# Delta stage of a decoder kernel: the decay matrix from broadcast rows of gate sums, without TensorE

## The chip, the cores and the metric

One Trainium2 chip, one program on all 8 cores. Each core computes 64 of the 512 positions of every batch row at the end; most of the work ahead of that is done by every core for all positions. The metric is the device time of the slowest core in microseconds.

## The reference

A decoder of two layers; the change lies in the second layer's attention, a gated delta rule with 16 heads of 128 features over 4 sequences of 512 tokens:

```python
beta = jax.nn.sigmoid(hidden_states @ W_b)
g = -jnp.exp(A_log) * jax.nn.softplus(hidden_states @ W_a + dt_bias)
def step(S, inp):
    q_t, k_t, v_t, g_t, b_t = inp
    S = S * jnp.exp(g_t)[..., None, None]
    kv_mem = jnp.einsum('bhk,bhkv->bhv', k_t, S)
    delta = (v_t - kv_mem) * b_t[..., None]
    S = S + jnp.einsum('bhk,bhv->bhkv', k_t, delta)
    o_t = jnp.einsum('bhk,bhkv->bhv', q_t, S)
    return (S, o_t)
```

In chunks of 128 tokens this becomes matrices. One of them is the decay from token j to token i of a chunk, exp(sum of g over the tokens between them) for j before i. That matrix is what the change computes in another way.

## The kernel before, in words

`delta_attention` runs as five programs, one for each engine, that meet only in semaphores. A *head* is one of 16; for each there are 4 sequences, taken in two *pairs* (`PAIRS = 32`, `S = 2` sequences side by side, `C = 4` chunks each). `at(i, s)` gives head and sequence of pair i. All engines walk the same loop of 36 iterations `it`, and in each of them work on three pairs at once: pair `a = it` is projected, convolved and turned (`project`, `turn_k`, `gram`, `turn_v`), pair `n = it - 3` is inverted (`off_left`, `off_both`, and on VectorE `turned_inverse`, `double5`, `decayed_left`, `double6`), pair `r = it - 4` is scanned over its chunks (`weigh`, `grow`, `recall`, `outputs`). The order in each iteration is written out by hand (TensorE from L1566, ScalarE from L1765, VectorE from L2048).

Between gram and inversion lies GpSimd's `solve` (L1836): for each head, so for two pairs together, it inverts the 32x32 diagonal blocks by 31 outer products and 31 subtractions, which depend on each other. SP carries the data: `grams_of` stores the diagonal blocks of `n_t` to DRAM (L1306), `blocks_of` loads them as `da_blocks_in` (L1315), `inverses_of` stores the result (L1323), `inverse_of` loads it into `da_u` (L1333). In an odd iteration SP first waits for the solve, stores and loads the inverse of the even pair, then waits for VectorE's second `n_t` of this iteration (L1302) and issues `grams_of` and `blocks_of` for the next solve. VectorE's `turned_inverse` (L1962) waits for `da_u`, TensorE's `off_left` at level 5 (L1470) for its result. VectorE's next steps stand behind it in program order, up to the second `scaled_gram` (L1950) of the iteration, which writes that `n_t`.

The decay matrix now: GpSimd's `decays` (L1834) multiplies the mask "up to" with each token's gate into `gm`, two products of 128x512 a pair, behind the solve of the pair's head. TensorE's `decays(n, s)` (L1455) multiplies that with the mask "after", which sums the gates between two tokens, into `side_bank`, and adds -30000 in the last chunk's own 64 columns where the key comes after the query (L1457, bf16). `decays(n, 0)` stands ahead of `grow` 1, `decays(n, 1)` behind `recall` 3. ScalarE's `expo` (L1706) takes the exponential of `side_bank` into `d_t[s]`. VectorE multiplies with `d_t` in `decayed_left` (L1982), `double6` (L1988, L1990) and `end_invert` (L2000, `p_t`). `side_bank` also holds the results of `outputs`, the scores and the norms, so `decays` waits for their readers. Ahead of the loop `decay_sums` (L1387 on TensorE, L1649 on ScalarE) makes the sums of gates of all chunks.

## Time and profile before

| | |
|---|---|
| runs shown, us | 2313.62, 2348.92, 2433.51 (median 2348.92) |
| the profiled execution, us | 2314.92 |
| its span on the slowest core (core 2), us | 2313.4 |
| spans of the eight cores, us | 2295.0 to 2313.4 |
| mean granted clock of the eight | 0.911 to 0.919 |
| busy on core 2, share of the span | TensorE 82%, VectorE 61%, ScalarE 46%, GpSimd 38% |
| the delta stage's loop on core 2 | about 919 to 2138 us |

The profile is one execution. Its own time is 1.5 us more than its span, and it agrees with the lowest of the three runs. The granted clock is TensorE's, as a share of 2.4 GHz.

### The profile page before, as it was taken

How to read it: one execution, taken by the hardware profiler on the slowest of the kernel's cores; microseconds unless marked ns; L12 is line 12 of the kernel's file. 1: busy time of each engine (PE TensorE's matmuls, PEld its weight loads, DVE VectorE, ACT ScalarE, POOL GpSimd, SP SyncE). 2: the span in 40 equal slices, each digit the busy share in tenths (PEclk: the TensorE clock that was granted, in tenths of full speed). 3: DMA queues.
4: the chain of work that ended last, by engine and by line, in shares of the span. 5: the costliest groups of instructions: out<-in, count | busy, mean ns of one | idle time of the engine just before them, and what ended most of it. 6: DMA issues, size and time to landing. Idle time of an engine off the chain costs nothing. (4 is left out here: it accounts for less than half of the span.)

```text
span 2313.4 us, 41553 instructions; the slowest of 8 cores (2295.0 to 2313.4 us)
## 1 busy us (share of the span) xinstructions
PE 1890.8 (82%) x11750; PEld 1134.1 (49%) x11750; DVE 1401.7 (61%) x2878; ACT 1072.0 (46%) x2612; POOL 882.0 (38%) x1240
## 2 busy tenths in 40 slices
PE   6999968888266665868999989999999998967775
PEld 3444434434133333445665656665656666545452
DVE  0554456776466773656776777766777666743235
ACT  1111137666456654545555555655556555532111
POOL 1101101111256552156645466554665455651000
PEclk9999989988687887989999999999999999977887
DMA  7000042100000001110111101111011110002900
GB/s 207 19 19 0 0 147 72 38 28 14 18 1 1 1 1 50 28 26 22 36 33 35 36 13 37 32 36 38 11 38 31 36 38 13 18 10 83 259 1 9
DMA packets 107597, 88.69 MB, mean 38 GB/s; under 512 B 76912, under 2 KB 86256, under 8 KB 104048
## 3 DMA queue, kind: packets, MB, share of 16 engines
q1 hardware_dynamic: 105648, 76.32, 12.2%
q10 hardware_dynamic: 1728, 9.71, 1.4%
q8 instruction: 104, 1.70, 0.3%
q14 instruction: 117, 0.96, 0.1%
HBM read 76.55 MB, written 8.91 MB: 37 GB/s over the span
## 5 line engine op out<-in xcount | busy, mean ns | idle before, releaser
L1408 PE MATMUL bank<-da_x_t,da_weights 128*128 128x512 f32 x1024 | 502.2, 616 | 2.0 <-ACT da_decay_end L1654 1.4
L1852 POOL TENSOR_TENSOR da_outer_product<-da_blocks_in,da_blocks_inv 64x31 f32<-64x31 f32 (+15 forms) x496 | 273.1, 551 | 274.6 <-DMA da_blocks_in<-da_grams 204.6
L1856 POOL TENSOR_TENSOR da_blocks_inv<-da_blocks_inv,da_outer_product 64x31 f32<-64x31 f32 (+15 forms) x496 | 273.5, 551 | 72.0 <-POOL da_outer_product L1852 1.5
L1408 PEld LDWEIGHTS bank<-da_x_t,da_weights 128*128 128x128 f32 x1024 | 181.4, 196 | 148.6 <-issue 146.2
L1919 DVE SCALAR_TENSOR_TENSOR da_k_feat<-bank,da_taps,da_k_feat 128x511 f32<-128x511 f32 (+2 forms) x192 | 143.4, 747 | 29.0 <-ACT da_k_feat L1663 15.2
L1919 DVE SCALAR_TENSOR_TENSOR da_v_feat<-bank,da_taps,da_v_feat 128x511 f32<-128x511 f32 (+2 forms) x192 | 143.0, 745 | 19.1 <-ACT da_v_feat L1663 4.9
L1834 POOL TENSOR_TENSOR da_gm<-squares,da_g_log 128x512 f32<-128x512 f32 x64 | 66.2, 1044 | 196.1 <-PE bank L1457 195.8
L1455 PE MATMUL bank<-da_gm,squares 128*128 128x512 f32 x128 | 74.9, 670 | 76.9 <-POOL da_gm L1834 76.8
L852 PE MATMUL bank<-w_tern,tf_xq_t 128*128 128x352 bf16 x512 | 103.5, 361 | 39.0 <-DVE tf_h L1038 38.7
L529 ACT ACTIVATE xa_probs<-bank,xa_neg_max 128x512 f32<-128x512 f32 x128 | 87.0, 685 | 77.4 <-DVE xa_neg_max L613 74.7
L613 DVE TENSOR_REDUCE xa_neg_max<-bank 128x1 f32<-128x512 f32 x128 | 82.3, 685 | 62.7 <-PE bank L450 62.6
L1719 ACT ACTIVATE da_rest<-bank,da_scales 128x128 f32<-128x128 f32 x192 | 61.3, 370 | 118.3 <-PE bank L1507 117.7
L429 POOL TENSOR_TENSOR x_tok<-x_tok,xa_mixed 128x512 f32<-128x512 f32 x16 | 20.3, 1268 | 227.0 <-DVE xa_mixed L634 227.0
L460 PE MATMUL bank<-squares,xa_probs 128*128 128x128 f32 x512 | 75.0, 291 | 36.0 <-DVE xa_probs_t L625 30.6
L2032 DVE SCALAR_TENSOR_TENSOR da_state<-da_state,da_decay_end,bank 128x128 f32<-128x128 f32 x128 | 40.2, 344 | 104.6 <-PE bank L1513 103.3
L460 PEld LDWEIGHTS bank<-squares,xa_probs 128*128 128x128 f32 x512 | 58.2, 147 | 89.6 <-issue 89.6
L1675 ACT ACTIVATE da_k_tok<-bank 128x512 f32<-128x512 f32 x64 | 38.2, 597 | 137.8 <-PE bank L1418 137.8
L813 POOL TENSOR_SCALAR tf_h<-tf_h 128x1408 f32<-128x1408 f32 x16 | 79.0, 4937 | 52.8 <-ACT tf_h L945 52.1
L280 POOL TENSOR_TENSOR la_q_t<-la_q_relu,la_decay_row 128x512 f32<-128x512 f32 x16 | 20.7, 1303 | 205.3 <-ACT la_q_relu L239 91.0
L1513 PEld LDWEIGHTS bank<-da_rest,da_k_tok 128*128 128x128 f32 x384 | 60.4, 210 | 77.0 <-issue 76.4
L852 PEld LDWEIGHTS bank<-w_tern,tf_xq_t 128*128 128x128 bf16 x512 | 53.1, 110 | 85.3 <-issue 53.7
L1513 PE MATMUL bank<-da_rest,da_k_tok 128*128 128x128 f32 x384 | 73.0, 316 | 24.5 <-ACT da_rest L1719 23.4
(343 smaller groups left out, 4303.9 us busy)
## 6 DMA issues: line engine op xcount, KB each, us to landing
da_weights<-qkvz_dram SPq DMA_DIRECT2D x16, 1024.0 KB, 5.1
raw<-gate_t_dram ACTq DMA_DIRECT2D x4, 1408.0 KB, 15.1
la_x_t<-x_t_dram SPq DMA_DIRECT2D x4, 1024.0 KB, 10.6
x_tok<-x_dram SPq DMA_DIRECT2D x1, 4096.0 KB, 30.8
xa_ctx_tok<-ctx_dram SPq DMA_DIRECT2D x16, 256.0 KB, 3.0
xa_ctx_t<-ctx_tiles_dram SPq DMA_DIRECT2D x16, 256.0 KB, 2.7
da_grams<-x_tok SPq DMA_DIRECT2D x128, 32.0 KB, 1.6
da_blocks_in<-da_grams SPq DMA_DIRECT2D x16, 256.0 KB, 3.6
```

The costliest lines, as they stand in the source:

```text
L460: mm = pe.transpose(turn_bank[g][:, j * P:(j + 1) * P], probs[t % 2][:, g, j, n * P:(n + 1) * P], ident)
L529: act.activation(probs[t % 2][:, g, j, :], score_bank(j, g)[:, :], ACT.Exp, bias=neg_max[t % 2][:, j, g:g + 1], accum_out=total[t % 2][:, ...
L613: dve.tensor_reduce(neg_max[t % 2][:, j, g:g + 1], score_bank(j, g)[:, :], AX.X, ALU.max, negate=True) \
L813: pool.tensor_scalar(h[i % 2][s][:, :], h[i % 2][s][:, :], ROUND - 128.0, ROUND + 127.0, ALU.max, ALU.min) \
L852: mm = pe.matmul(psum[k % 2 * 2 + up][:, 0:CHUNK], xq_t[s][:, c, :], gate_w(c, up, k), start=c == 0, stop=c == KT - 1)
L1408: mm = pe.matmul(project_bank[s][:, :], weights[h % 2][:, c, K + n, :], x_t[:, c, b, :], start=c == 0, stop=c == KT - 1)
L1455: pe.matmul(side_bank[:, :], squares[:, C_AFTER, :], gm[s][:, :, :].rearrange("p c n -> p (c n)"), start=True, stop=False)
L1513: pe.matmul(first[s], k_tok[i % TOKENS][:, s, c, :], rest[s][:, :], start=True, stop=True) \
L1834: pool.tensor_tensor(gm[s][:, :, :], squares[:, C_UPTO, :].unsqueeze(1).to_broadcast([P, C, P]), wide(chunks_of(i, s, g_log), P), ALU.mult ...
L1852: pool.tensor_tensor(product, blocks_in[:, 0:j, j:j + 1].to_broadcast(shape), blocks_inv[:, j:j + 1, j:Z0].to_broadcast(shape), ALU.mult) \
L1856: pool.tensor_tensor(blocks_inv[:, 0:j, j:Z0], blocks_inv[:, 0:j, j:Z0], product, ALU.subtract) \
L1919: dve.scalar_tensor_tensor(conv[:, k:SEQ], project_bank[s][:, 0:SEQ - k], taps[:, h, (K + n) * TAPS + 3 - k:(K + n) * TAPS + 4 - k], conv[ ...
```

## The change

The gate sums inside a chunk (`cum`) are kept, turned so that a tile and head is a row of 128 tokens, and stored to DRAM. For each pair SP broadcasts the rows of its 8 tiles to all partitions of `diff[i % 2]` (1024 runs of 512 bytes, 512 KB). GpSimd subtracts each token's own sum (a column) and takes the minimum with 0, one instruction a chunk, then adds the -30000 mask in the last chunk's own columns behind a wait for itself. ScalarE takes the exponential in place. `gm`, `d_t`, the two bf16 tiles and TensorE's `decays` are gone. The waits that `decays` made for the readers of `side_bank` stand ahead of `outputs` now.

```diff
+    sums_dram = nc.dram_tensor("da_decay_sums", (TILES, H, P), F32, kind="Internal").ap()
...
-            ident_b, notyet_b = sb("ident_b", [P, P], BF16), sb("notyet_b", [P, P], BF16)
+            cum = sb("cum", [P, TILES, H])
...
-            gm, d_t = two("gm", [P, C, P]), two("d_t", [P, C, P])
+            diff = [sb(f"diff{d}", [P, S, C, P]) for d in range(2)]
...
+            cum_rows = k_tok[4][:, 0, 0:2, :]
...
+            def d_t(i, s):
+                return diff[i % 2][:, s]
...
+                def rows_of(i):
+
+                    h, b = at(i, 0)
+                    sp.wait_ge(*dve_scores.now(i - 2, "p_t"))
+                    sp.wait_ge(rows_in, 32 + 16 * i)
+                    sp.dma_start(diff[i % 2][:, :, :, :].rearrange("p s c n -> p (s c) n"),
+                                 sums_dram[b * C:(b + S) * C, h, :].partition_broadcast(P)).then_inc(rows_in, 16)
...
+                sp.wait_ge(*act_pre.now(0, "cum_rows"))
+                for n in range(2):
+                    sp.dma_start(sums_dram[n * TILES // 2:(n + 1) * TILES // 2, :, :].rearrange("t h p -> (t h) p"), cum_rows[:, n, :]) \
+                        .then_inc(rows_in, 16)
+
                 for it in range(PAIRS + 2):
                     if it % 2 == 0 and 2 <= it // 2 + 1 < H:
                         weights_of(it // 2 + 1)
                     if it % 2 == 1 and has(it - 3):
                         inverses_of(it // 2 - 1)
                         inverse_of(it - 3)
+                    if has(it - 2):
+                        rows_of(it - 2)
                     if has(it):
                         grams_of(it)
...
+                def turn_sums():
+
+                    pe.wait_ge(*act_pre.now(0, "end"))
+                    for n in range(2):
+                        mm = pe.transpose(psum[5][:, n * P:(n + 1) * P],
+                                          cum[:, n * TILES // 2:(n + 1) * TILES // 2, :].rearrange("p c h -> p (c h)"), ident)
+                    mm.then_inc(*pe_pre.step("turn_cum"))
...
-                def decays(i, s):
...
-                    pe.matmul(side_bank[:, :], squares[:, C_AFTER, :], gm[s][:, :, :].rearrange("p c n -> p (c n)"),
-                              start=True, stop=False)
-                    pe.matmul(side_bank[:, C * P - OWN:C * P], ident_b[:, :], notyet_b[:, P - OWN:P], start=False, stop=True) \
-                        .then_inc(*pe_side.step(f"decay{s}"))
...
                 def queries(i):
-                    pe.wait_ge(*act_side.now(i, "decay1"))
...
                 def outputs(i):
-                    pe.wait_ge(*act_side.now(min(i + 1, PAIRS - 1), "decay1"))
                     pe.wait_ge(*dve_scores.now(i, "p_t"))
-                    pe.wait_ge(*dve_output.now(i - 1, "o"))
...
                         decay_sums()
-                        pe.wait_ge(*act_pre.now(0, "end"))
+                        turn_sums()
+                        pe.wait_ge(*act_pre.now(0, "cum_rows"))
...
-                    if has(n):
-                        decays(n, 0)
...
-                    if has(n):
-                        decays(n, 1)
...
                     products(1, 1, 2, 3)
+                    pe.wait_ge(*dve_output.now(r - 1, "o"))
+                    pe.wait_ge(*dve_scores.now(min(n, PAIRS) - 1, "p_t"))
+                    pe.wait_ge(*dve_query.now(min(it // 2, H) - 1, "norms"))
                     if has(r):
                         outputs(r)
...
+                                                 (cum[:, :, :], psum[4][:, 0:TILES * H], ACT.Copy, "cum"),
...
+                    act.wait_ge(*pe_pre.now(0, "turn_cum"))
+                    act.activation(cum_rows[:, :, :].rearrange("p n t -> p (n t)"), psum[5][:, 0:2 * P], ACT.Copy).then_inc(*act_pre.step("cum_rows"))
...
                 def expo(i, s):
-                    act.wait_ge(*pe_side.now(i, f"decay{s}"))
-                    act.wait_ge(*dve_scores.now(i - 1, "p_t"))
-                    act.activation(d_t[s][:, :, :], blocks(side_bank[:, :]), ACT.Exp).then_inc(*act_side.step(f"decay{s}"))
+                    act.wait_ge(*pool_decay.now(i, f"diff{s}"))
+                    act.activation(d_t(i, s), d_t(i, s), ACT.Exp).then_inc(*act_side.step(f"decay{s}"))
...
                 def decays(i):
+                    h, _ = at(i, 0)
+                    pool.wait_ge(rows_in, 32 + 16 * (i + 1))
                     for s in range(S):
-                        pool.wait_ge(*pe_side.now(i - 1, f"decay{s}"))
-                        pool.tensor_tensor(gm[s][:, :, :], squares[:, C_UPTO, :].unsqueeze(1).to_broadcast([P, C, P]),
-                                           wide(chunks_of(i, s, g_log), P), ALU.mult).then_inc(*pool_decay.step(f"gm{s}"))
+                        for c in range(C):
+                            did = pool.tensor_scalar(diff[i % 2][:, s, c, :], diff[i % 2][:, s, c, :], chunk_of(i, s, c, cum), 0.0,
+                                                     ALU.subtract, ALU.min)
+                        did.then_inc(*pool_decay.step(f"low{s}"))
+                        pool.wait_ge(*pool_decay.now(i, f"low{s}"))
+                        own = diff[i % 2][:, s, C - 1, P - OWN:P]
+                        pool.tensor_tensor(own, own, squares[:, C_NOTYET, P - OWN:P], ALU.add).then_inc(*pool_decay.step(f"diff{s}"))
```

## Rows read from the trace of the kernel before

**Rows 1.** Waits of thirteen heads, 1083 to 2014 us: total us, times, longest.
```profile
POOL da_outer_product L1852 <- DMA da_blocks_in<-da_grams: 131.6, 13, 12.0
...
PE bank L1455 <- POOL da_gm L1834: 43.6, 13, 6.0
...
DVE da_t L1962 <- DMA da_u<-da_inverses: 37.3, 13, 3.9
...
PE bank L1470 <- DVE da_t L1962: 9.8, 8, 2.5
```

**Rows 2.** Timeline of SP, first and last of 16: start us, us, line.
```profile
1012.21 0.48 SPq L1323 DMA_DIRECT2D da_inverses<-da_blocks_inv  x1
...
2084.12 0.45 SPq L1323 DMA_DIRECT2D da_inverses<-da_blocks_inv  x1
```

**Rows 3.** Timeline of SP, one turn of the loop.
```profile
1512.44 0.45 SPq L1323 DMA_DIRECT2D da_inverses<-da_blocks_inv  x1
...
1533.37 1.78 SPq L1306 DMA_DIRECT2D da_grams<-x_tok  x4
...
1536.47 0.47 SPq L1315 DMA_DIRECT2D da_blocks_in<-da_grams  x1
```

**Rows 4.** Timeline of GpSimd, start of the next solve.
```profile
1540.07 0.24 POOL L1852 TENSOR_TENSOR da_outer_product<-da_blocks_in,da_blocks_inv 64x31 f32<-64x31 f32 x1 [9.41 <-DMA da_blocks_in<-da_grams]
```

**Rows 5.** Timeline of VectorE, the same turn.
```profile
1520.00 1.33 DVE L1962 STREAM_TRANSPOSE da_t<-da_u 32x256 f32<-32x256 f32 x3 [2.60 <-DMA da_u<-da_inverses]
...
1525.14 0.61 DVE L2032 SCALAR_TENSOR_TENSOR da_state<-da_state,da_decay_end,bank 128x128 f32<-128x128 f32 x2 [0.86 <-PE bank L1513]
```

**Rows 6.** Timeline of TensorE, the same turn.
```profile
1513.83 2.05 PE L1455 MATMUL bank<-da_gm,squares 128*128 128x512 f32 x2 [4.01 <-POOL da_gm L1834]
...
1521.58 0.87 PE L1470 MATMUL bank<-da_t,x_tok 32*32 32x32 f32 x32 [0.23 <-DVE da_t L1962]
...
1527.26 1.02 PE L1455 MATMUL bank<-da_gm,squares 128*128 128x512 f32 x2
...
1528.15 1.96 PE L1408 MATMUL bank<-da_x_t,da_weights 128*128 128x512 f32 x4
```

**Rows 7.** Windows: us, busy PE, PEld, DVE, ACT, POOL, granted clock, DMA, GB/s.
```profile
1514.00:1520.00 6.00, 6.00 (x17) 3.55 (x18) 0.69 (x2) 2.05 (x9) 2.14 (x4) 0.61 0.27 48
...
1594.00:1596.00 2.00, 2.00 (x3) 0.67 (x2) 0.56 (x1) 1.57 (x5) 0.00 (x0) 0.50 0.03 8
...
2096.00:2100.00 4.00, 4.00 (x54) 3.02 (x53) 2.99 (x10) 0.73 (x2) 0.00 (x0) 0.50 0.02 4
```

**Rows 8.** Timeline of VectorE, the next head.
```profile
1590.28 1.33 DVE L1962 STREAM_TRANSPOSE da_t<-da_u 32x256 f32<-32x256 f32 x3 [2.96 <-DMA da_u<-da_inverses]
...
1596.79 0.77 DVE L2032 SCALAR_TENSOR_TENSOR da_state<-da_state,da_decay_end,bank 128x128 f32<-128x128 f32 x2 [2.23 <-PE bank L1513]
```

**Rows 9.** Timeline of SP, the next head.
```profile
1605.27 2.95 SPq L1306 DMA_DIRECT2D da_grams<-x_tok  x4
```

**Rows 10.** GpSimd by line and shape: busy us, mean ns, idle before.
```profile
L813 POOL TENSOR_SCALAR tf_h<-tf_h 128x1408 f32<-128x1408 f32 x16 | 79.0, 4937 | 52.8 <-ACT tf_h L945 52.1
...
L803 POOL TENSOR_SCALAR tf_xn<-tf_xn 128x512 f32<-128x512 f32 x16 | 30.9, 1930 | 59.5 <-ACT tf_xn L909 59.5
...
L1864 POOL TENSOR_TENSOR x_tok<-x_tok,da_z_gate 128x128 f32<-128x128 f32 x32 | 13.8, 448 | 36.2 <-DVE x_tok L2037 36.2
```

**Rows 11.** DMA issues by line: KB each, median us to landing.
```profile
tf_gate_norm<-gate_norm_dram SPq DMA_DIRECT2D x1, 256.0 KB, 5.4
```

**Rows 12.** Instructions that touch `da_d_t`: min/median/max ns.
```profile
L1982 DVE TENSOR_TENSOR da_u<-da_u,da_d_t x64: 414/418/952, 1028.2 to 2121.7; 128x256 f32<-128x256 f32 x64
```

**Rows 13.** Timeline of TensorE, the stage's tail.
```profile
2098.60 1.92 PE L1455 MATMUL bank<-da_gm,squares 128*128 128x512 f32 x2
...
2118.91 1.91 PE L1455 MATMUL bank<-da_gm,squares 128*128 128x512 f32 x2
```

**Rows 14.** Timeline of TensorE, the stage's start.
```profile
919.36 3.67 PE L1408 MATMUL bank<-da_x_t,da_weights 128*128 128x512 f32 x8 [1.39 <-ACT da_decay_end L1654]
```

More of the change, by code:

```diff
@@ L1206, in delta_attention @@
             pe_invert = staged("pe", "invert", ["yt5", "uu5", "yt6", "uu6"])
-            pe_side = Steps(sem("pe_side"), each("decay", S))
             pe_scores = Steps(sem("pe_scores"), ["qk"])
@@ L1229, in delta_attention @@
             dve_query = Steps(sem("dve_query"), ["tap1", "tap2", "tap3", "silu", "z_gate", "norms"])
-            pool_decay = Steps(sem("pool_decay"), each("gm", S))
+            pool_decay = Steps(sem("pool_decay"), [f"{n}{s}" for s in range(S) for n in ("low", "diff")])
             pool_pre = Steps(sem("pool_pre"), ["zero0", "zero1", "zero_t"])
@@ L1360, in _ @@
             def _(pe):
-                for e in (pe_pre, *pe_project, *pe_turn, *pe_invert, pe_side, pe_scores, *pe_scan, pe_out, pe_query):
+                for e in (pe_pre, *pe_project, *pe_turn, *pe_invert, pe_scores, *pe_scan, pe_out, pe_query):
                     pe.sem_inc(*e.start())
@@ L1650, in decay_sums @@
                     act.wait_ge(*pe_pre.now(0, "sums"))
-                    for dst, src, name in ((decay[:, :, :], psum[4][:, 0:TILES * H], "decay"),
-                                           (gains[:, 1, :, :], psum[4][:, TILES * H:2 * TILES * H], "to_end"),
-                                           (decay_end[:, :, :], psum[5][:, 0:TILES * H], "end")):
-                        act.activation(dst.rearrange("p c h -> p (c h)"), src, ACT.Exp).then_inc(*act_pre.step(name))
+                    for dst, src, func, name in ((decay[:, :, :], psum[4][:, 0:TILES * H], ACT.Exp, "decay"),
+                                                 (cum[:, :, :], psum[4][:, 0:TILES * H], ACT.Copy, "cum"),
+                                                 (gains[:, 1, :, :], psum[4][:, TILES * H:2 * TILES * H], ACT.Exp, "to_end"),
+                                                 (decay_end[:, :, :], psum[5][:, 0:TILES * H], ACT.Exp, "end")):
+                        act.activation(dst.rearrange("p c h -> p (c h)"), src, func).then_inc(*act_pre.step(name))
+                    act.wait_ge(*pe_pre.now(0, "turn_cum"))
+                    act.activation(cum_rows[:, :, :].rearrange("p n t -> p (n t)"), psum[5][:, 0:2 * P], ACT.Copy).then_inc(*act_pre.step("cum_rows"))
                 def tap(i, s, n, name):
@@ L1981, in decayed_left @@
                     dve.wait_ge(*act_side.now(i, f"decay{s}"))
-                    dve.tensor_tensor(u[:, :, 0:HP], u[:, :, 0:HP], d_t[s][:, :, 0:HP], ALU.mult).then_inc(*dve_invert[s].step("u_left"))
+                    dve.tensor_tensor(u[:, :, 0:HP], u[:, :, 0:HP], d_t(i, s)[:, :, 0:HP], ALU.mult).then_inc(*dve_invert[s].step("u_left"))
                 def double6(i, s):
@@ L1987, in double6 @@
                     left, right = pairs_of(6)[0]
-                    dve.tensor_tensor(u[right, :, right], u[right, :, right], d_t[s][right, :, right], ALU.mult) \
+                    dve.tensor_tensor(u[right, :, right], u[right, :, right], d_t(i, s)[right, :, right], ALU.mult) \
                         .then_inc(*dve_invert[s].step("u_right"))
-                    dve.tensor_tensor(u[left, :, right], new(s, left, C * HP, HP), d_t[s][left, :, right], ALU.mult) \
+                    dve.tensor_tensor(u[left, :, right], new(s, left, C * HP, HP), d_t(i, s)[left, :, right], ALU.mult) \
                         .then_inc(*dve_invert[s].step("u_decay"))
@@ L1999, in end_invert @@
                     for s in range(S):
-                        did = dve.tensor_tensor(p_t[i % 2][:, s, :], scores[:, own_rows(s)], d_t[s][:, C - 1, P - OWN:P], ALU.mult)
+                        did = dve.tensor_tensor(p_t[i % 2][:, s, :], scores[:, own_rows(s)], d_t(i, s)[:, C - 1, P - OWN:P], ALU.mult)
                     did.then_inc(*dve_scores.step("p_t"))
```

17 lines of the change are left out of this document (3 added, 14 removed).

## Prediction

> **What bounds the kernel now.** The change lies inside the delta stage, so I read that stage first by its waits and then as a chain in order of time. The waits of 13 whole heads [rows 1] show two things side by side. TensorE waits 43.6 us for `da_gm`, once a head, and GpSimd waits 131.6 us for `da_blocks_in`, also once a head: 10.1 us each time. VectorE waits 37.3 us for `da_u`, the solve's result, in the same heads. TensorE, the busiest engine, feeds GpSimd, and GpSimd in turn stops TensorE, so the two stand in one loop. The loop has a mark on SP's queue, the store of the inverses when a solve has ended. There are 16 of them, from 1012.21 to 2084.12 us [rows 2]: 1071.9 / 15 = 71.5 us a head (two pairs).
>
> One turn of it, in the head whose solve ends at 1512.4 us. The inverses are stored at 1512.44 and `da_u` is loaded back [rows 3]; VectorE's transposes start at 1520.00, 7.6 us after the store [rows 5]. The next `da_grams` issue, which ends VectorE's part, is at 1533.37: 13.4 us. `da_blocks_in` is issued at 1536.47 [rows 3] and the solve starts at 1540.07 [rows 4]: 6.7 us. The rest of 71.5, some 43.8 us, is the solve, GpSimd alone. So TensorE, though the page has it busy for 82% of the span, is not the bound here: it only gives parts of one leg. In the 13.4 us leg these are `off_left`, `weigh` and `grow`, from 1521.58 on [rows 6], for which VectorE waits 0.86 us at 1525.14 and hardly otherwise [rows 5].
>
> The wait for `da_gm` is not a leg. It ends at 1513.83, and the `off_left` that uses the inverse starts at 1521.58, after an idle of 0.23 us more [rows 6]. Both are released by the same solve, the second 7.7 us later, through the DMAs and the transposes, which the change leaves as they are.
>
> **The change part by part.** *TensorE loses* 64 pairs of matmuls. At full clock one is 1528.15 - 1527.26 = 0.89 us [rows 6], 3.6 us a head. It loses the `da_gm` wait too (43.6 / 13 = 3.4 us a head). Both gains fall ahead of `off_left`, which still has to wait for `da_t`: 9.8 us in 8 of 13 heads now [rows 1], in every head afterwards. So I count nothing for them; TensorE arrives some 7 us earlier and stands there. Late next is the inverse, at its old time.
>
> *The idle time moves into the leg.* After the 4.01 us of idle, the granted clock of 1514 to 1520 is 0.61, that is 4.7 of 6 us at 1.2 GHz and the rest at 2.4, and the first `decays` takes 2.05 us against 1.02 for the same work at full clock [rows 6, 7]. Today this slow spell lies before `off_left`, where it costs nothing. In some heads it already lies behind it: in the next head TensorE waited for `da_t` once more, the clock of 1594 to 1596 was 0.50, VectorE stood 2.23 us instead of 0.86, and from transposes to grams it took 1605.27 - 1590.28 = 15.0 us instead of 13.4 [rows 7 to 9]. Of 14 heads read in this way (these two are their kinds), nine take 13.4 to 13.9 and five 15.0 to 15.2, mean 14.1. Behind a longer stand, with the slow spell starting at `off_left`, I take half of such a spell as lost before `grow`, a little under 4.7 / 2: 2.2 us, so 13.4 + 2.2 = 15.6 us, 1.5 more than the mean of today. Fourteen heads: +21 us. Ends: if the clock holds, every head takes 13.4, 14 x -0.7 = -10 us; if all 3.5 us of TensorE's work between `off_left` and `grow`'s end (1521.58 to 1525.14) runs at half clock, 16.9 us, 14 x 2.8 = +39 us. The first head, whose TensorE stands 15 us ahead of `decays` now, is taken at +2 by the same half spell.
>
> *GpSimd* gets, for each pair, 8 tensor_scalar of 128x128 and 2 adds of 128x64 in place of 2 products. The tensor_scalars in the trace are 1.93 us at 512 columns and 4.94 at 1408: 3.36 ns a column and 0.21 us a call, so 0.64 us at 128; a 128x128 tensor_tensor is 0.45 [rows 10]. Estimate for a pair: 8 x 0.64 + 2 x 0.45 = 6.0 us. Ends: 8 x 0.2 + 0.6 = 2.2, and 8 x 1.93 + 0.9 = 16.3. The cover is the gap from a solve's end to the next `da_blocks_in`, 27.6 us [rows 3, 4]: the first pair ends at +6, the second cannot start before its rows have landed. SP issues these behind the four `da_u`, at about +5.8. No 512-byte broadcast is in the trace; the nearest row is a broadcast of 256 KB at 5.4 us [rows 11]. For 512 KB I take 6 us, near that row, as a landing holds a fixed part (ends: 5, and 11 for twice the row), landing at +12, second pair done at +18, clear and eye at +19. Nine microseconds are left: 0 in the sum. The rows of the even pair are asked for an iteration ahead, behind the weights; their wait for `p_t` is met at the end of one iteration, and the `n_t` for which `grams_of` waits behind it comes in the middle of the next, half of 71.5 / 2 us later, so that SP has some 17 us to spare. `expo(n, 0)` runs at +12 and its rows are ready by +3: 0.
>
> *VectorE beside GpSimd.* `decayed_left` reads two tiles in SBUF and takes 0.41 us, but up to 0.95 [rows 12]. By program order it stands at about +18, ahead of the second `scaled_gram`, at the end of the second GpSimd pair. Between 0 and 2 x 0.5 us a head; I take 0.3, as they just miss: 15 x 0.3 = +4 us. The Trainium skill (SBUF - State Buffer, Who interferes with whom) says that a VectorE instruction with two SBUF inputs and a GpSimd instruction that reads SBUF hold one port for a whole instruction, whoever starts first. By that rule, were both always caught, the term would be two whole tensor_scalars, 1.3 us a head, 19 us in place of 4; the 0.95 us of the trace agree with it.
>
> *ScalarE* reads SBUF for PSUM and stays off the loop: 0. *The ends.* In the tail no projections cover TensorE, and three `decays` stand in its chain: two at half clock, as those at 2098.60 and 2118.91 [rows 13], 1.8 us each (twice 0.9), and one between them at full clock, 0.9: -4.5 us. In the prologue TensorE already waits for ScalarE (until 919.36 [rows 14]), and now also for one more copy, two transposes and the copy of their result: some 0.3 + 0.6 + 0.4 us, +1.3.
>
> Sum: 21 + 2 + 4 - 4.5 + 1.3 = +24 us. The span 2313.4 becomes 2337, and with the 1.5 us that the execution has outside its span 2339 us. That execution, 2314.9 us, stands at the lowest of the three runs shown; their median 2348.9 is 1.5% above it and I do not forecast its share of slow executions.
>
> **The rivals.** *(a) TensorE was the bound.* If the loop could follow, a head would lose the stalls, (43.6 + 9.8) / 13 = 4.1 us, and 3.6 us of matmuls: 15 x 7.7 = 115, about 2200 us. For it: TensorE is the busiest engine, and the stall [rows 1] that carries the name of the removed tile. Against: GpSimd waits 10.1 us in every head for what the loop brings, and the solve is the larger half of the period.
>
> *(b) No difference in either direction.* The loop stands, and the clock costs no more than today because the slow spell is over or comes late: -10 + 0 + 0 - 4.5 + 1.3 = -13, 2302 us.
>
> *(c) Slower: GpSimd's extra work outgrows its cover.* Place: the second pair's subtractions ahead of the next solve. Price: at the upper end, 16.3 us a pair, it ends at +32.6, clear and eye at +33.7, 6.1 us behind the blocks: 15 x 6.1 = 92, with the forecast's own terms 2339 + 92 = 2431 us. It decides from a pair of (27.6 - 1.1) / 2 = 13.2 us on, or from rows that land later than +20. For it: the trace has no such short tensor_scalar with a column of numbers as its operand, only ones with constants. Against: the fit gives half of that price.
>
> *(d) Slower: the clock.* With the upper end of the second part, 39 + 2 + 4 + 1.3 - 4.5 = +42, and the port's 1 us a head on top (+11): 2368 us. For it: in the tail, where TensorE stands again and again, the clock of 2096 to 2100 was 0.50 [rows 7]. Against: there it had no projections to run.
>
> **How the numbers follow.** Forecast 0.50, (b) 0.15, (a) 0.10, (c) 0.09, (d) 0.16. A measurement of this kernel tells about 2%, 46 us, from no change. Faster by over that is (a) and little else: 0.10. Slower by over that is (c) and two thirds of (d): 0.20. Within: 0.70. The forecast's own range is 2315 to 2362. To hold 8 in 10 it reaches down over (b), to 2290, and up over (d) with a part of (c), to 2395.
>
> **What would show it.** Right: the distance of inverse stores stays at 71 to 74 us; TensorE's wait for `da_t` grows from 10 to some 100 us over the stage while its wait for `da_gm` is gone; transposes to grams take over 15 us in nearly all heads with the granted clock at 0.50 behind `off_left`; GpSimd still waits for `da_blocks_in`, but about 7 us less. A tensor_scalar of 0.64 us and rows that land in 6 us show the cover. Wrong: a distance of stores below 70 us (then the loop had a leg in `decays`), or no wait of GpSimd for blocks (then it is the bound).

## The result, and the profile after

The changed kernel takes 2456.45 us (median of 4 runs, 2438.45 to 2486.55), the kernel before beside it 2346.36: ratio 1.052, 95% interval 1.033 to 1.072. It is slower; 2339 was forecast, and the measured time lies outside the range. The ratios here and below leave out executions in which the cores of one die were granted a lower clock; the medians do not.

The page of the changed kernel, its groups of instructions and its DMA issues, has what GpSimd and the new transfer cost, beside [rows 10, 11]:

```profile
span 2458.1 us, 41276 instructions; the slowest of 8 cores (2372.3 to 2458.1 us)
...
L1843 POOL TENSOR_SCALAR da_diff<-da_diff,da_cum 128x128 f32<-128x128 f32 x256 | 184.7, 738 | 298.0 <-DMA da_diff<-da_decay_sums 298.0
...
da_diff<-da_decay_sums SPq DMA_DIRECT2D x32, 512.0 KB, 19.5
```

A tensor_scalar is 0.74 us where 0.64 was forecast. The rows land 19.5 us after they are issued (median; 14.2 to 28.8) where 6 were taken, and GpSimd stands 298 us for them. Its waits from 1100 to 2100 us (total us, times, longest) answer to [rows 1]:

```profile
POOL da_diff L1843 <- DMA da_diff<-da_decay_sums: 240.0, 13, 24.2
...
DVE da_t L1975 <- DMA da_u<-da_inverses: 50.8, 9, 9.8
...
PE bank L1480 <- DVE da_t L1975: 44.4, 9, 9.1
...
POOL da_outer_product L1865 <- DMA da_blocks_in<-da_grams: 36.3, 6, 10.6
```

The wait for `da_gm` is gone and the one of `off_left` for `da_t` has grown, as forecast, though to 44 us where some 100 over the stage were forecast. GpSimd's wait for the blocks, 131.6 us before, is mostly replaced by one for the rows. The stores of the inverses on SP's timeline, first and last of 16, as [rows 2]:

```profile
1028.67 0.48 SPq L1336 DMA_DIRECT2D da_inverses<-da_blocks_inv  x1
...
2219.19 0.45 SPq L1336 DMA_DIRECT2D da_inverses<-da_blocks_inv  x1
```

(2219.19 - 1028.67) / 15 = 79.4 us a head on this core, where it was 71.5. One turn, SP and then GpSimd, as [rows 3, 4]:

```profile
1535.27 0.45 SPq L1336 DMA_DIRECT2D da_inverses<-da_blocks_inv  x1
1538.27 1.78 SPq L1346 DMA_DIRECT2D da_u<-da_inverses  x4
1540.20 0.38 SPq L1305 DMA_DIRECT2D da_diff<-da_decay_sums  x1
1558.90 1.78 SPq L1319 DMA_DIRECT2D da_grams<-x_tok  x4
1563.44 0.47 SPq L1328 DMA_DIRECT2D da_blocks_in<-da_grams  x1
```

```profile
1561.80 2.78 POOL L1843 TENSOR_SCALAR da_diff<-da_diff,da_cum 128x128 f32<-128x128 f32 x4 [19.44 <-DMA da_diff<-da_decay_sums]
...
1569.62 0.25 POOL L1865 TENSOR_TENSOR da_outer_product<-da_blocks_in,da_blocks_inv 64x31 f32<-64x31 f32 x1 [0.21 <-POOL da_blocks_inv L1856]
```

The rows are asked for at +4.9 and are there at +26.5, not at +12. The pair's 6.4 us and the two instructions that prepare the solve (clear and eye) then stand openly ahead of the solve, which starts at +34.4; its blocks, issued at +28.2, had come before that. The grams too are late on the same queue: from their issue to that of the blocks it takes 4.5 us, 3.1 in [rows 3]. While the rows are under way, the windows of this core (columns as in [rows 7]) show the DMA engines up to 77% busy while little is moved:

```profile
1540.00:1545.00 5.00, 0.95 (x29) 0.98 (x30) 2.48 (x7) 0.00 (x0) 2.20 (x5) 0.54 0.40 27
1545.00:1550.00 5.00, 5.00 (x20) 2.87 (x16) 1.15 (x5) 2.44 (x7) 0.00 (x0) 0.50 0.77 29
```

The share falls to 0.45 and 0.15 in the next two windows, at 30 and 29 GB/s. Engines that are busy and move little look like a transfer that waits for its source; whether it does, the runs below decide. Over all heads of this core, read leg by leg from the stores, the transposes, the grams, the blocks and the solve's start, the 7.9 us divide into 1.7 (store to transposes), 3.0 (transposes to grams), 1.9 (grams to blocks) and 1.7 (blocks to solve); the solve itself is 0.3 shorter. The largest new wait of the profile, GpSimd's, is thus not where most of the time went in directly. The first and the third leg, 3.6 us together, end in transfers that share the queue with the rows. Of the 3.0 us between transposes and grams, 1.7 are still there on the page's core of a_long below, where the rows land fast: they are not the rows'.

### The profile page after: what moved, and what is told of

It reads as the page before. It is cut to its first block and busy times, and to the rows that moved or that the text cites. A ratio compares the mean times of both kernels' runs of the same rounds, so it can differ in the third digit from the quotient of the medians.

```text
span 2458.1 us, 41276 instructions; the slowest of 8 cores (2372.3 to 2458.1 us)
## 1 busy us (share of the span) xinstructions
PE 1907.4 (78%) x11552; PEld 1156.5 (47%) x11560; DVE 1394.3 (57%) x2878; ACT 1078.2 (44%) x2612; POOL 1015.3 (41%) x1496
## 5 line engine op out<-in xcount | busy, mean ns | idle before, releaser
L1434 PE MATMUL bank<-da_x_t,da_weights 128*128 128x512 f32 x1024 | 517.4, 632 | 1.5 <-ACT da_k_tok L1662 0.8
L1865 POOL TENSOR_TENSOR da_outer_product<-da_blocks_in,da_blocks_inv 64x31 f32<-64x31 f32 (+15 forms) x496 | 265.0, 534 | 163.5 <-DMA da_blocks_in<-da_grams 92.1
L1843 POOL TENSOR_SCALAR da_diff<-da_diff,da_cum 128x128 f32<-128x128 f32 x256 | 184.7, 738 | 298.0 <-DMA da_diff<-da_decay_sums 298.0
L1434 PEld LDWEIGHTS bank<-da_x_t,da_weights 128*128 128x128 f32 x1024 | 187.3, 203 | 145.7 <-issue 143.1
L1480 PE MATMUL bank<-da_t,x_tok 32*32 32x32 f32 (+1 forms) x1536 | 74.5, 217 | 107.8 <-DVE da_t L1975 89.7
L1480 PEld LDWEIGHTS bank<-da_t,x_tok 32*32 32x32 f32 (+1 forms) x1536 | 65.9, 129 | 117.2 <-issue 111.7
L1496 PE MATMUL bank<-da_u,da_y 32*32 32x32 f32 (+1 forms) x1536 | 80.2, 215 | 44.0 <-issue 40.9
L1522 PE MATMUL bank<-da_rest,da_k_tok 128*128 128x128 f32 x384 | 72.8, 317 | 35.3 <-ACT da_rest L1726 34.5
L450 PE MATMUL bank<-xa_ctx_tok,xa_x_scaled 64*128 64x512 f32 x256 | 88.1, 774 | 13.4 <-DMA xa_ctx_tok<-ctx_dram 10.5
## 6 DMA issues: line engine op xcount, KB each, us to landing
da_diff<-da_decay_sums SPq DMA_DIRECT2D x32, 512.0 KB, 19.5
```

The source lines that it names most:

```text
L450: mm = pe.matmul(score_bank(j, g)[:, :], x_scaled[t % 2][rows, j * P:(j + 1) * P], ctx_tok[t % 2][rows, :], start=True, stop=True)
L1434: mm = pe.matmul(project_bank[s][:, :], weights[h % 2][:, c, K + n, :], x_t[:, c, b, :], start=c == 0, stop=c == KT - 1)
L1480: mm = pe.matmul(out[right, c * z:(c + 1) * z], n_t(i, s)[left, c, right], t_[left, s, c, 0:z], start=True, stop=True)
L1522: pe.matmul(first[s], k_tok[i % TOKENS][:, s, c, :], rest[s][:, :], start=True, stop=True) \
L1843: did = pool.tensor_scalar(diff[i % 2][:, s, c, :], diff[i % 2][:, s, c, :], chunk_of(i, s, c, cum), 0.0, ALU.subtract, ALU.min)
L1865: pool.tensor_tensor(product, blocks_in[:, 0:j, j:j + 1].to_broadcast(shape), blocks_inv[:, j:j + 1, j:Z0].to_broadcast(shape), ALU.mult) \
```

## The experiments

The mean over the eight cores of three parts tells more than one span: up to the first store, the distance of stores, and from the last store to the span's end. In the profiled execution of the kernel before they are 1007.6, 71.18 (times 15) and 230.0 us, sum 2305.4; in the changed kernel 1014.6, 77.54 and 238.4, sum 2416.2. So the loop has 95 of the 111 us, 7 lie ahead of it and 8 behind it. Runs whose label starts with a_ are edits of the changed kernel, those with b_ of the kernel before. A landing is the time from a transfer's issue to its arrival.

**Is it the rows, and what of them?** *a_norows* leaves the spreading out for 30 of 32 pairs:

```
-                    if has(it - 2):
+                    if has(it - 2) and it - 2 < 2:
                         rows_of(it - 2)
```

GpSimd's wait for the rows is shortened to match, and it waits for the readers of the tile in their place.

> Leaves out the broadcast of the rows from the third pair on (30 of 32), so the decays of those pairs are computed from stale tiles; GpSimd, ScalarE, VectorE and TensorE do all their work. Theory (the late rows cost the time: they land after 19.5 us, GpSimd waits for them, and grams_of stands behind them): the distance of the inverse stores falls from some 78 us to 72 to 73, the time to about 2340 (2320 to 2365), as the forecast's other terms gave. Rival (GpSimd's subtractions, the shared port and the slow clock cost the time): it stays at 2420 to 2460.

Measured: 1.0185 (1.0131 to 1.0238), parts 1011.9, 73.26 and 238.6; the kernel's output is not the reference's. With the transfer the greater part of the loss goes. *a_distinct* keeps a transfer of the same size and run length, but reads another 512 bytes for each partition and row, 1 KB apart (other data: the decays are not the reference's):

```
-                                 sums_dram[b * C:(b + S) * C, h, :].partition_broadcast(P)).then_inc(rows_in, 16)
+                                 A["qkvz"][h].rearrange("p (j n) -> p j n", n=2 * P)[:, :, 0:P]).then_inc(rows_in, 16)
```

> Reads the same 1024 runs of 512 bytes for each pair, but each partition its own (from the weights in DRAM), in place of 128 times the same 8 rows; so the decay matrix is of other numbers. If reading the same DRAM rows 128 times is what makes a landing 19.5 us: 5 to 8 us here, and some 2340 us as without rows. If the count of short runs is: 15 to 20 us as before and 2430 to 2470 us.

Measured: landing 4.3 us, 1.0191 (1.0121 to 1.0261), 72.7 a head: not the count of short runs. *a_long* writes the sums so that a pair's eight rows lie behind each other, one run of 4 KB (the stores ahead of the loop, not shown, become 16 instead of 2, here and in the two runs after it):

```
-    sums_dram = nc.dram_tensor("da_decay_sums", (TILES, H, P), F32, kind="Internal").ap()
+    sums_dram = nc.dram_tensor("da_decay_sums", (H, TILES, P), F32, kind="Internal").ap()
...
-                                 sums_dram[b * C:(b + S) * C, h, :].partition_broadcast(P)).then_inc(rows_in, 16)
+                                 sums_dram[h, b * C:(b + S) * C, :].partition_broadcast(P)).then_inc(rows_in, 16)
```

> The sums lie in DRAM with the tiles of a head one behind the other, so a pair's rows are one run of 4 KB for each partition: 128 runs of 4 KB, still 128 times the same bytes. If the count of short runs makes the landing long: 4 to 6 us and 2330 to 2360 us. If the same bytes read 128 times do: 14 us or more and 2430 us or more.

Measured: landing 3.9 us, 2349.3, ratio 1.0124 (1.0103 to 1.0145), parts 1011.9, 72.66 and 238.1. So 128 partitions reading the same bytes does no harm by itself either. Its waits from 1100 to 2080 us, and one of the kernel before from 1083 to 2014:

```profile
POOL da_outer_product L1865 <- DMA da_blocks_in<-da_grams: 183.0, 14, 14.7
PE bank L1480 <- DVE da_t L1975: 68.4, 13, 7.7
...
POOL da_diff L1843 <- DMA da_diff<-da_decay_sums: 27.3, 13, 3.2
```

```profile
POOL da_gm L1834 <- PE bank L1457: 159.4, 17, 13.8
```

TensorE waits for `da_t` once a head, as forecast. But GpSimd's wait for the blocks, forecast to shrink by some 7 us a head, has grown from 10.1 to 13.1. Before the change it also stood 159.4 us for TensorE to read `da_gm`; the forecast did not count that stand, which goes with `decays` and makes more room than the subtractions take.

After these three I held that short runs of the same bytes for all partitions are slow. The next two took that theory away. *a_pitch1k* has a table of (H, TILES, 2 * P), of which P are used: runs of 512 bytes, the same for all, 1 KB apart. *a_pitch17* has one unused row behind each tile's 16:

```
-    sums_dram = nc.dram_tensor("da_decay_sums", (TILES, H, P), F32, kind="Internal").ap()
+    sums_dram = nc.dram_tensor("da_decay_sums", (TILES, H + 1, P), F32, kind="Internal").ap()
```

> The changed kernel with the sums laid out as head, tile, token in DRAM with a gap of 512 bytes behind each tile's row: still eight runs of 512 bytes per partition, the same bytes read by all 128 partitions, but 1 KB apart instead of 8 KB. Theory (short runs of the same few bytes are what makes the transfer slow, wherever they lie): rows land in 14 us or more, GpSimd's wait for them stays at 100 us or more in the 1000 us of the stage, time 2420 or more. Rival (the 8 KB between the rows is what makes it slow): rows land in 4 to 6 us as with one long run (3.9), time 2345 to 2365. In between (7 to 12 us): both have a share.

> The changed kernel with one unused row behind each tile's 16, so that a head's eight rows lie 8704 bytes apart instead of 8192; everything else, runs of 512 bytes read by all 128 partitions, stays. Theory (short runs of the same few bytes): landing 14 us or more, time 2420 or more. Rival (a distance that is a power of two puts all eight rows on one place of the memory): landing 4 to 6 us, time 2345 to 2365. If the rows of a_pitch1k land fast and these slowly, distance as such is the cause.

The DMA issues of a_pitch1k and then of a_pitch17:

```profile
da_diff<-da_decay_sums SPq DMA_DIRECT2D x32, 512.0 KB, 4.0
```

```profile
da_diff<-da_decay_sums SPq DMA_DIRECT2D x32, 512.0 KB, 4.1
```

The ratios, 1.0145 (1.0038 to 1.0253) and 1.0053 (0.9987 to 1.0119), have wide intervals; the landings decide. 16 rows of 512 bytes put a pair's rows 8192 bytes apart; 8704 bytes apart they land in 4.1 us instead of 19.5. *b_probe* and *b_probe2* measure the transfer by itself, behind the stage, one pattern after the other (on all eight cores alike); the loop of b_probe that issues them:

```
+                for k, read in enumerate(reads + reads):
+                    sp.dma_start(spare[:, :, :], read).then_inc(spare_in, 16)
+                    sp.wait_ge(spare_in, 16 * (k + 1))
```

> The kernel before with twenty transfers behind its stage, each issued when the last has landed, nothing else in the queues: six runs of 512 bytes to each of 128 partitions (384 KB), twice over ten patterns of the source. Eight spread the same six rows over all partitions, 0.5 (one run of 3 KB), 1, 2, 4, 8, 8.5, 16 and 32 KB apart; the ninth reads another 512 bytes for each partition and row, every one of them at a multiple of 8 KB; the tenth another 512 bytes for each, 1 KB apart. Theory (what makes the rows late is a distance of 8 KB, by which all reads that are under way together fall on one place of the memory; that the same bytes are read again and again does no harm): 3 to 4 us at 0.5, 1, 2 and 8.5 KB and for the tenth, 12 to 16 at 8, 16 and 32 KB and for the ninth, 4 KB in between. Rival (it takes both, the 8 KB and the same bytes for all): the ninth lands in 3 to 5 us. Second rival (it needs the load of the stage): all within 5 us.

> As b_probe, with fourteen transfers of 384 KB, twice seven patterns: (1) six rows of 512 bytes 8 KB apart, the same for all 128 partitions (18.6 us in b_probe); (2) six rows 8 KB apart, each partition its own; (3) as (1), but two sets of rows, one for each half of the partitions, in two transfers; (4) eight sets, each for 16 partitions, in eight transfers; (5) three rows of 1 KB, 8 KB apart, the same for all; (6) two rows of 1.5 KB; (7) one row of 3 KB. Theory (it takes both: rows 8 KB apart and many readers of the same few): (2) lands in 3 to 6 us, (3) and (4) fall with the number of readers of one row towards that, (5) to (7) fall from (1) with the number of separate rows. Rival (8 KB between the rows one partition reads is enough): (2) takes 12 us or more, as (3) and (4).

The DMA issues of b_probe on the page's core, in windows with one each (second turn): 2, 4, 8, 8.5, 16 and 32 KB apart, then the ninth and the tenth pattern:

```profile
da_spare<-qkvz_dram SPq DMA_DIRECT2D x1, 384.0 KB, 9.8
da_spare<-qkvz_dram SPq DMA_DIRECT2D x1, 384.0 KB, 9.0
da_spare<-qkvz_dram SPq DMA_DIRECT2D x1, 384.0 KB, 18.6
da_spare<-qkvz_dram SPq DMA_DIRECT2D x1, 384.0 KB, 4.2
da_spare<-qkvz_dram SPq DMA_DIRECT2D x1, 384.0 KB, 19.4
da_spare<-qkvz_dram SPq DMA_DIRECT2D x1, 384.0 KB, 12.6
da_spare<-qkvz_dram SPq DMA_DIRECT2D x1, 384.0 KB, 3.4
da_spare<-qkvz_dram SPq DMA_DIRECT2D x1, 384.0 KB, 4.6
```

At 0.5 and 1 KB it was 4.6 and 4.9. The ninth, every read at a multiple of 8 KB, lands in 3.4 us: the theory that the distance does it alone fell, and its rival held. Nor does it need the load of the stage. b_probe2 (second turn) settles what that left: the same six rows for all 16.3 us; six rows 8 KB apart that each partition has for itself 4.4:

```profile
da_spare<-qkvz_dram SPq DMA_DIRECT2D x1, 384.0 KB, 16.3
da_spare<-qkvz_dram SPq DMA_DIRECT2D x1, 384.0 KB, 4.4
```

Two sets of rows, one for each half, took some 9.5 us, eight sets some 6 (from the first issue to the next pattern's; more than half of that is the issuing, as each of the eight landed in 2.3 to 2.7). Three rows of 1 KB landed in 10.5 and 12.3, two of 1.5 KB in 7.5, one of 3 KB in 4.4 and 5.6. So it takes both, all partitions reading the same few rows and a distance of a large power of two between these, and it eases with fewer readers of a row and with fewer rows. The slow distances that were run are 8, 16 and 32 KB; a multiple of 8 KB that is no power of two was not, and why the memory is slow there no run shows. The Trainium skill (DMA: Bandwidth & Descriptors, Latency and other measured facts) reports that copies between tensors in DRAM lose rate when their rows lie at large powers of two and get it back from a few KB of padding. The landing of 4.1 us with the padded row agrees with it in kind, with 512 bytes of padding; the 4.4 us of own rows 8 KB apart show that here the distance alone does no harm.

**How it costs.** *b_rows* is the kernel before with such a transfer (six rows, 8 KB apart) into a tile that nobody reads, at the place of the rows on SP's queue:

```
+                    if has(it - 2):
+                        sp.wait_ge(spare_in, 16 * (it - 2))
+                        sp.dma_start(spare[:, :, :], A["qkvz"][(it - 2) // 2][0:6, 0:P].partition_broadcast(P)).then_inc(spare_in, 16)
```

> The kernel before, unchanged in what it computes, with one more transfer at the place of the rows: six rows of 512 bytes, 8 KB apart, of an input, spread over all 128 partitions, into a tile that nobody reads; nobody waits for it but the next such transfer. Theory (most of the harm is GpSimd's wait for late rows; what the slow transfer does to the others in the queue is the smaller part): grams and blocks issued 0.5 to 1.5 us later a head, 2335 to 2365. Rival (the slow transfer does its harm by what queues behind it): 2400 or more. If the transfer lands in 6 us or less here, the address or tensor matters and the run tells nothing on the queue: within 5 us of the kernel before.

Measured: landing 15.5 us, 1.0121 (1.0024 to 1.0219), parts 1009.0, 73.22 and 229.3: 2.04 us a head, 31 us in all, with nobody waiting for the data; 0.5 to 1.5 a head were expected. From a_long to the changed kernel the slow landing costs 4.88 a head, 73 us. Some two fifths of its price is thus the queue, or a little more, as b_rows' transfer is the shorter one. The rest, by subtraction and not by a run of its own, is GpSimd's wait and what follows from it. *a_early* tried to give the rows more time, by issuing them ahead of the inverses:

```
+                    if has(it - 2):
+                        rows_of(it - 2)
                     if it % 2 == 1 and has(it - 3):
                         inverses_of(it // 2 - 1)
                         inverse_of(it - 3)
-                    if has(it - 2):
-                        rows_of(it - 2)
```

> Only the place on SP's queue changes: rows_of(it - 2) stands ahead of inverses_of, so the odd pair's rows are issued at the start of the iteration instead of behind the solve. Theory (it is the lateness of 19.5 us behind the solve and in front of grams_of): the landing stays long, but GpSimd's wait for rows falls from 298 us to under 60 and the time to 2340 to 2380 us. Rival (the sheer traffic of the rows slows the other transfers wherever it lies): 2420 us or more.

Measured: 2689.4 (fastest 2636.0), slower by far, so the theory fell. GpSimd's wait for the rows, over the stage, is 186.5 us and not under 60, and VectorE now waits 181.8 us for `da_u` (1100 to 2100 us), which comes behind the inverses. The DMA issues of the page's core:

```profile
da_diff<-da_decay_sums SPq DMA_DIRECT2D x32, 512.0 KB, 23.2
...
da_inverses<-da_blocks_inv SPq DMA_DIRECT2D x16, 256.0 KB, 18.1
```

The inverses landed in 2.8 us behind nothing and need 18.1 behind the rows (15.6 on core 4). Of this kernel only the landing is used here, not the size of the time. The Trainium skill (the same page, Two DMAs through the same engine are not ordered) says that within one queue of an engine descriptors start in order; the 2.8 and 18.1 us agree with it.

**The clock in the leg.** *a_long_warm* adds to a_long matmuls that nobody reads, while TensorE waits for `da_t`:

```
+                    if it % 2 and has(n):
+                        for _ in range(22):
+                            pe.matmul(side_bank[:, 400:512], ident, squares[:, C_ONES, 0:112], start=True, stop=True)
                     scan(n, off_left, 5)
```

> The changed kernel with one 4 KB run per partition (2349.3 before) and 22 matmuls of 128x112 whose result nobody reads, some 4 us, ahead of the second pair's off_left, where TensorE waits for VectorE. Theory (the step transposes to grams costs 15.6 us instead of 13.4 because TensorE, with less work, is granted half its clock there): the step comes back to 13.3 to 14.2, minus 1.4 to 2.2 us a head, time 2315 to 2330, with the granted clock of the 6 us ahead of the grams at 0.9 or more. Rival (the clock there is not what lengthens the step): 2345 to 2355, the step stays at 15.6.

Measured: 1.0043 (0.9981 to 1.0105) against 1.0124 (1.0103 to 1.0145) of a_long. The intervals just meet, so the leg decides. In a_long's windows the clock behind `off_left` (at 1539.09) is 0.63 and 0.52; on core 4 of a_long_warm, behind the one at 1690.75, it is 1.00:

```profile
1539.00:1541.00 2.00, 1.91 (x36) 1.88 (x37) 1.41 (x7) 0.02 (x1) 1.22 (x2) 0.63 0.05 12
1541.00:1543.00 2.00, 2.00 (x5) 0.97 (x5) 0.62 (x1) 1.84 (x7) 1.85 (x4) 0.52 0.00 0
```

```profile
1690.70:1692.70 2.00, 1.95 (x38) 1.70 (x39) 1.46 (x6) 0.29 (x2) 1.46 (x2) 1.00 0.00 0
```

From transposes to grams a_long takes 15.6 us (mean of 15 heads on the page's core), a_long_warm 14.3 on core 4. By heads it is 13.4 to 13.5 in the five where the added matmuls end just as `da_t` becomes ready, or up to 0.8 us ahead of it, 15.0 to 15.1 in the three where they end 1.4 to 1.7 us ahead (there the granted clock is 0.50 in the second 2 us behind `off_left`; in the head at 1475 us, one of the five, it is 1.00), and 14.0 to 15.9 in the six where they run on 0.7 us or more behind it and hold `off_left` up. The first head, where they end early, has 14.5. *b_order* and *a_long_warm_order* move one step of VectorE out of the same leg, in the kernel before and in a_long_warm:

```
-                    scan(n, decayed_left)
                     if has(a):
                         scaled_gram(a, 1)
+                    scan(n, decayed_left)
+                    if has(a):
                         silu(a, 0, 1, "v")
```

> The kernel before with one step moved on VectorE: decayed_left of the scan (some 0.65 us) behind scaled_gram of the first pair's second tile instead of ahead of it, which is on the way from the transposes to the grams. Theory (the leg of the loop is a chain, so what is taken out of it comes off every head): 0.5 to 0.75 us a head, minus 8 to 12 us, ratio 0.995 to 0.997. Rival (TensorE waits for decayed_left instead): no difference or slower.

> The changed kernel with one 4 KB run per partition, the 22 matmuls of 128x112 that nobody reads ahead of off_left (together 1.0043 of the kernel before), and decayed_left behind scaled_gram of the second tile (which alone made the kernel before 0.9951). Theory (the three sit on different terms of the loop and add up): 1.0043 times 0.9951, ratio 0.997 to 1.002, so the changed kernel, with all that was found mended, comes level with the kernel before. Rival (a term of the change is left that none of them touches): 1.005 or more.

Measured: b_order 0.9951 (0.9930 to 0.9971), 70.40 a head, minus 0.78: the fastest kernel with all of the computation, 2307.42 us. a_long_warm_order 1.0042 (1.0013 to 1.0072): parts 1012.7, 70.91 and 237.8. Against the kernel before the loop is made up for by the two, and what is left is 5.1 us ahead of it and 7.8 behind it; the sum 0.997 to 1.002 was missed, since I had not yet seen the tail. But the reordering helps the kernel before too. Against b_order, which has it without the change, the loop still costs 0.51 us a head, 8 us in all, and the kernel 0.9%.

**The tail.** The same stretch behind the last store, on the pages' cores of the kernel before and of a_long, same columns:

```profile
2090.00:2134.00 44.00, 37.35 (x344) 28.40 (x345) 20.64 (x63) 13.53 (x40) 1.96 (x3) 0.81 0.29 100
```

```profile
2118.00:2162.00 44.00, 37.55 (x317) 32.08 (x318) 19.05 (x58) 12.19 (x36) 8.78 (x16) 0.50 0.33 112
```

Without the long `decays` TensorE is granted half its clock for all of the stage's tail. That the clock goes with the time can be read within one kernel. In b_order's profiled execution, which has the `decays`, seven cores were granted 0.73 to 0.84 there and took 226.8 to 229.9 us behind the last store. Core 4 was granted 0.57 and took 237.1, nearly what the changed kernel takes at 0.50. Cores 1 and 4:

```profile
2071.00:2115.00 44.00, 37.45 (x351) 27.97 (x352) 22.11 (x66) 13.26 (x40) 1.96 (x3) 0.84 0.28 100
```

```profile
2066.00:2110.00 44.00, 39.18 (x323) 31.28 (x321) 18.31 (x55) 12.16 (x36) 1.96 (x3) 0.57 0.30 100
```

*a_long_tail* fills the last head's wait with 80 of the matmuls above and puts 10 ahead of the last pair; *a_long_all* does so (72 and 10) with a_long_warm_order:

```
+                    fill = 80 if it == PAIRS + 1 else 10 if it == PAIRS + 2 else 0 if it % 2 and has(n) else 0
+                    for _ in range(fill):
+                        pe.matmul(side_bank[:, 400:512], ident, squares[:, C_ONES, 0:112], start=True, stop=True)
```

> The changed kernel with one 4 KB run per partition (2349.3, its span 38.0 us above that of before: 2.6 ahead of the first store, 26.0 in the loop, 9.4 behind the last store) and matmuls of 128x112 that nobody reads in the stage's tail alone: 80 in the last head's 18 us in which TensorE waits for the transposes' tile, 10 ahead of the last pair's off_left. Theory (the 9.4 us are the clock: the tail of before rises from 0.61 to 0.88 behind its last two long `decays`, that of the change stays at 0.50 for 50 us): the granted clock behind them is 0.8 or more, and from the last store to the end it takes 229 to 232 us instead of 238.6, time 2338 to 2345. Rival (the 9.4 us are something else in the output's stage): 237 to 240 behind the last store, 2347 to 2352.

> a_long_warm_order (1.0042 of the kernel before, 2326; distance of stores 71.46 as before, and 238.7 us behind the last store against 229.3) with the matmuls of the tail as in a_long_tail, 72 and 10. Theory (the tail's clock is what is left): ratio 0.998 to 1.001, 2314 to 2320, so the changed kernel comes level with the kernel before, but not with the kernel before and the same reorder (0.9951). Rival (a term that none of these touches is left): 1.004 or more.

Measured: 1.014 (1.010 to 1.0179) and 1.0028 (1.0011 to 1.0046); behind the last store 240.3 and 239.2 us: no gain, and neither theory held. The windows of a_long_tail's core 5 show why this decides little:

```profile
2107.40:2123.40 16.00, 14.25 (x184) 13.58 (x182) 4.79 (x16) 2.85 (x8) 12.92 (x22) 1.00 0.24 59
2125.40:2137.40 12.00, 11.11 (x55) 9.34 (x56) 5.46 (x16) 2.20 (x8) 0.45 (x1) 0.50 0.94 304
```

The clock was 1.00 while the matmuls ran and fell again once the tail's own work was alone, and `off_left` started 2 us later behind them. So no run put the clock back where it was lost. That the clock is the price of the tail rests on the windows and on b_order's core 4; it is not shown by an edit.

**Was TensorE near the bound?** *b_short* and *a_long_short* leave out the work of 8 of the solve's 31 steps (columns 12 to 19):

```
-                        shape = [BLOCKS, j, Z0 - j]
+                        rows, cols = (1, 2) if 12 <= j < 20 else (j, Z0 - j)
+                        shape = [BLOCKS, rows, cols]
```

> The kernel before with 8 of the 31 elimination steps of GpSimd's solve (columns 12 to 19) reduced to one row of two elements, which leaves out that part of the blocks' inversion; by the rows of the solve's products (537 and 563 ns) and these steps' larger shapes it takes some 8.8 us out of a head's solve of 43.8. Theory (the loop through GpSimd's solve is the bound, and TensorE has only the 4 to 5 us of idle time a head that the rows show behind it): the distance of two stores falls from 71.5 to about 67, time 2240 to 2270, and GpSimd then waits for its blocks longer. Rival (TensorE's queue is the bound already before, and the solve is covered): 2300 or more. Second rival (nothing else is near): 62.7 a head, 2190.

> The changed kernel with one 4 KB run per partition (2349.3) and the same 8 elimination steps of the solve left out. Theory (the change does free TensorE of 3.6 us a head, which costs nothing and brings nothing as long as the loop through the solve is the bound): the same cut brings 110 to 130 us here, 2217 to 2240, so that this kernel is 20 to 50 us ahead of b_short, the other way round than with the full solve. Rival (TensorE's saving is worth nothing in any case, as it is given back to the slow clock): within 15 us of b_short or above it.

Measured: 2219.95 (0.9584; 0.9567 to 0.9602), faster than the 2240 to 2270 expected, and 2255.97 (0.9647; 0.958 to 0.9715; its two lowest runs 2223.2). The distance of stores is 65.56 in the one and 65.15 in the other. In b_short TensorE is the bound, busy for 585 of 600 us; on core 6 of a_long_short it is busy for 564:

```profile
1200.00:1800.00 600.00, 584.89 (x4641) 390.67 (x4640) 458.02 (x1037) 364.02 (x1062) 292.92 (x631) 1.00 0.14 33
```

```profile
1200.00:1800.00 600.00, 563.73 (x4643) 383.48 (x4643) 460.41 (x1055) 370.82 (x1071) 382.37 (x791) 1.00 0.20 50
```

The loop through the solve was the bound before, since a shorter solve makes both kernels faster. The solve is 7.8 us shorter in both. Of these 5.6 come off a head of the kernel before, where TensorE then stops it, and 7.5 off one of a_long. So the 3.6 us that the change takes from TensorE are worth 1.9 a head there; but a_long starts 1.5 behind, and 0.4 a head is left, not 20 to 50 us in all. As whole kernels the two come out level (lowest 2218.9 and 2223.2), as the rival had it. From b_short to a_long_short TensorE's waits for ScalarE's `da_rest` grew from 18.5 to 31.8 us (1100 to 2000 us) and those for `da_v_tok` and `da_y` by another 17, so much of what is saved is stood for elsewhere.

## Why the prediction was wrong

- *The step that failed* is in GpSimd's part: "For 512 KB I take 6 us, near that row, as a landing holds a fixed part (ends: 5, and 11 for twice the row), landing at +12". It lands in 19.5 us. The nearest row was near in bytes only: a broadcast of one row of 2 KB [rows 11] says nothing of eight rows that lie 8 KB apart, and the upper end scaled with bytes alone. With a landing in 4 us the kernel costs 1.2% (a_long), where the forecast's 24 us are 1.0%.
- *Its second half:* the rows were priced as something that only GpSimd waits for. Rival (c) had the condition, "rows that land later than +20", and these rows came at +26.5: its mechanism is what came, at a chance of 0.09, though it was priced for slow subtractions and not for late rows. And it did not price the transfers behind them in the queue, which alone cost 31 us in b_rows.
- *GpSimd's instructions:* 0.74 us instead of 0.64, a pair 6.4 instead of 6.0. Covered, as forecast, once the rows are in time, and more amply than forecast, since its stand for TensorE goes too (a_long).
- *The loop* as bound, and 0 for TensorE's savings: as forecast with the full solve (b_short, a_long).
- *The slow clock in the leg:* transposes to grams 15.6 us in a_long, as forecast. a_long's loop costs 15 x 1.48 = 22.2 us, where 21 + 2 stood. In a_long_warm the clock holds and the leg is 14.3.
- *The port, +4:* nothing beyond what was there before. The 64 `decayed_left` take 414/418/948 ns in the changed kernel, 414/418/952 in [rows 12]; over the eight cores their mean is 557 ns against 568, and 187 of 512 take over 500 ns in both.
- *The prologue* costs 4.3 us instead of 1.3 (a_long). It is the same 1011.9 in a_norows, with two stores and without the rows, and 2.4 of it are there by the first grams (936.7 against 934.3, means of the cores); the cause is open. *The tail* costs 8.1 instead of bringing 4.5, the second step that failed: I counted the removed `decays` as work taken from a chain and overlooked, by the windows above, that with them the clock is higher for what stands behind them. With the landing mended that miss makes most of the difference between the forecast's 24 us and a_long's 34.5 (mean of the cores' spans).

## What to carry to other kernels

Before a broadcast from DRAM is priced, look at the distance between its rows, not only at bytes and runs: a table of 16 rows of 512 bytes has its columns 8 KB apart, and one unused row or the other order of its dimensions takes the landing from 19.5 us to 4. Price a new transfer three times: for whom it serves, for what stands behind it in the queue, and at its place in that queue. And look at the granted clock behind a matmul before you remove it: the chain that stands there may run at half of it afterwards.

## What the runs showed of the hardware

- A broadcast of six rows of 512 bytes to 128 partitions (384 KB) landed, over eight cores and both turns of b_probe, in 3.2 to 6.9 us at distances of 0.5, 1 and 8.5 KB, 5.2 to 12.4 at 2 and 4, 16.0 to 21.3 at 8 and 16, 12.6 to 20.2 at 32. In b_probe2 it took 11.0 to 20.0 at 8 KB, and 3.5 to 5.5 with rows that each partition has for itself.
- A transfer of 256 KB issued behind such a broadcast of eight rows on the same queue landed in 18.1 us instead of 2.8 (a_early; 15.6 on its core 4).
- In a tail where TensorE was busy for 37.6 of 44 us with short matmuls, it was granted half its clock throughout (a_long); the kernel before, busy for 37.4 of 44 us there with three `decays` of 128x512 among them, had 0.81. In b_order the same 44 us at 0.84 and at 0.57 went with 226.8 and 237.1 us from the last store to the end.
